# Values in two blocks per unit of an ALiBi attention, and group-wise fills with earlier first loads in a small-head attention

## The diff under test

In the ALiBi attention, the values matmuls of a unit's four query tiles are issued in two blocks (tiles 0 and 3, then 1 and 2) at slots 8 and 9 of the unit instead of four at slots 6 to 9; "turned" holds eight tiles instead of four, and the waits count blocks. TensorE's order in a slot becomes scores, query projection, output projection, turn, key projection, value projection, values. The evictions of the projections move into the slot of their matmul: on ScalarE behind the exponentials and in front of the turned tile's copy, on VectorE the addition to out_sum in front of the turned tile's copy and the low parts behind it.

In the small-head attention the fills are made group by group and waited for by the first load of each group, no longer by the sync engine ahead of everything; the first group's loads are issued before the store of the other heads of batch 0; and the banks of the projections are renumbered, so that the first scores wait only for the banks that they use.

```diff
@@ Projections
-        pe.wait_ge(s["evac"].sem, s["evac"].at(B))
-        pe.wait_ge(self.taken.sem, self.taken.at(B * n_form))
+    def tensor_scores_free(self, pe):
+        last = [n for n in range(B * (len(self.per_b) + 1)) if n % len(self.banks) >= 4]
+        kinds = [divmod(n, len(self.per_b) + 1) for n in last]
+        pe.wait_ge(self.s["evac"].sem, self.s["evac"].at(max(b + 1 for b, kind in kinds if kind == len(self.per_b))))
+        pe.wait_ge(self.taken.sem, self.taken.at(max(b * len(self.per_b) + kind + 1 for b, kind in kinds
+                                                     if kind < len(self.per_b))))
+    def tensor_free(self, pe):
+        pe.wait_ge(self.s["evac"].sem, self.s["evac"].at(B))
+        pe.wait_ge(self.taken.sem, self.taken.at(B * len(self.per_b)))
@@ small_head_attention
-        projections.use(full, hi, lo, rope, [sc_ps[:, n // 2, n % 2] for n in range(4)]
-                        + [st_ps[:, n] for n in range(ST_BANKS)] + [o_ps[:]])
+        projections.use(full, hi, lo, rope, [st_ps[:, n] for n in range(ST_BANKS)] + [o_ps[:]]
+                        + [sc_ps[:, n // 2, n % 2] for n in range(4)])
...
                     projections.store(sp, 0, 0, 4, "store_first")
-                    projections.store(sp, 0, 4, heads, "store0")
                     stored("store_first")
...
                     gi, gp, n = at
+                    if isinstance(n, int) and n < BODY:
+                        sp.wait_ge(s["zeros"].sem, s["zeros"].at(2 * n + 2))
                     sp.wait_ge(s["st"].sem, s["st"].at(TILES * (n - 3)))
...
+                if now == -3:
+                    projections.store(sp, 0, 4, heads, "store0")
...
-            sp.wait_ge(s["zeros"].sem, s["zeros"].at(3))
             steps(sp, step)
...
-            nc.gpsimd.memset(qs[:].bitcast(F32), 0.0).then_inc(s["zeros"].sem, 1)
-            nc.gpsimd.memset(ks[:].bitcast(F32), 1.0).then_inc(s["zeros"].sem, 1)
+            for p in range(BODY):
+                nc.gpsimd.memset(qs[:, p].bitcast(F32), 0.0).then_inc(s["zeros"].sem, 1)
+                nc.gpsimd.memset(ks[:, p].bitcast(F32), 1.0).then_inc(s["zeros"].sem, 1)
...
+                if isinstance(i, int) and i * BODY + p == 0:
+                    projections.tensor_free(pe)
                 for name in ORDER:
...
             projections.tensor(pe)
+            projections.tensor_scores_free(pe)
@@ alibi_attention
-    TURN, VALUES = 4, 6
+    TURN, VALUES = 4, 8
...
-        turned = sb("turned", [P, 4, 2, T], F32)
+        turned = sb("turned", [P, 2 * KT, 2, T], F32)
@@ ScalarE, order in a slot (the instructions themselves are as before)
 out_pair (OUT)
-q_hi (Q + 1), k_hi (K + 1), v_pair (V + 1)
 exponentials of tile j - 1
+q_hi (Q), k_hi (K), v_pair (V)
 turned copy of tile j - TURN (now waits for pv of unit n - 2)
@@ VectorE, order in a slot
-out_sum (OUT + 1), q_lo (Q + 1), k_lo (K + 1)
 biased minimum of tile j
+out_sum (OUT)
 turned copy of tile j - TURN (now waits for pv of unit n - 2)
+q_lo (Q)
 reciprocal of tile j - 1
+k_lo (K)
@@ TensorE
-            def values(at):
-                m, n, qt = at
-                b = n % B
-                if qt == 0:
+            def values(at, block):
+                n, pair, b = at
+                if block == 0:
                     pe.wait_ge(s["vg"].sem, s["vg"].at(n + 1))
                     if n:
                         pe.wait_ge(s["raw"].sem, s["raw"].at(n))
-                name, count = evacuated(m)
-                pe.wait_ge(s[name].sem, s[name].at(count))
-                for kt in range(qt + 1):
-                    for h in range(2):
-                        mm = nc.tensor.matmul(o_ps[half[h], qt * P:(qt + 1) * P], v[:, b, kt, half[h]],
-                                              turned[:, m % 4, h, kt * P:(kt + 1) * P], start=kt == 0, stop=kt == qt)
+                    pe.wait_ge(s["turn_dve"].sem, s["turn_dve"].at((KT - 1) * (n + 1)))
+                    pe.wait_ge(s["turn_act"].sem, s["turn_act"].at(n + 1))
+                for qt in (block, KT - 1 - block):
+                    for kt in range(qt + 1):
+                        for h in range(2):
+                            mm = nc.tensor.matmul(o_ps[half[h], qt * P:(qt + 1) * P], v[:, b, kt, half[h]],
+                                                  turned[:, (KT * n + qt) % (2 * KT), h, kt * P:(kt + 1) * P],
+                                                  start=kt == 0, stop=kt == qt)
                 mm.then_inc(s["pv"].sem, 1)
...
                 if at := tile(j):
                     scores(at)
+                if at := unit(j, Q):
+                    project(at, 0)
+                if at := unit(j, OUT):
+                    output(at)
                 if at := tile(j - TURN):
                     turn(at)
-                if at := unit(j, Q):
-                    project(at, 0)
                 if at := unit(j, K):
                     project(at, 1)
                 if at := unit(j, V):
                     project_v(at)
-                if at := unit(j, OUT):
-                    output(at)
-                if at := tile(j - VALUES):
-                    values(at)
+                for block in range(2):
+                    if at := unit(j, VALUES + block):
+                        values(at, block)
```

More of the change, by code:

```diff
@@ L559, in _ @@
         def _(pool):
-            nc.gpsimd.memset(qs[:].bitcast(F32), 0.0).then_inc(s["zeros"].sem, 1)
-            nc.gpsimd.memset(ks[:].bitcast(F32), 1.0).then_inc(s["zeros"].sem, 1)
+            for p in range(BODY):
+                nc.gpsimd.memset(qs[:, p].bitcast(F32), 0.0).then_inc(s["zeros"].sem, 1)
+                nc.gpsimd.memset(ks[:, p].bitcast(F32), 1.0).then_inc(s["zeros"].sem, 1)
             nc.gpsimd.memset(vg[:], 1.0).then_inc(s["zeros"].sem, 1)
-            pool.wait_ge(s["zeros"].sem, s["zeros"].at(3))
+            pool.wait_ge(s["zeros"].sem, s["zeros"].at(2 * BODY + 1))
             pool.wait_ge(s["evac"].sem, s["evac"].at(B))
@@ L756, in small_head_attention @@
         s["paired"].end(NG)
-    s["zeros"].end(3)
+    s["zeros"].end(2 * BODY + 1)
     projections.end()
@@ L1577, in _ @@
                         act.wait_ge(s["out"].sem, s["out"].at(n - 1))
-                    act.wait_ge(s["pv"].sem, s["pv"].at(KT * (n + 1)))
+                    act.wait_ge(s["pv"].sem, s["pv"].at(2 * (n + 1)))
                     nc.scalar.activation(o_sb[:, n % 2], o_ps[:], ACT.Copy).then_inc(s["raw"].sem, 1)
[L1580 to L1597, removed]
                 if at := tile(j - 1):
@@ L1607, in _ @@
                                              accum_out=sums[:, m % 4, h:h + 1]).then_inc(s["exp"].sem, 1)
+                if at := unit(j, Q):
+                    n, pair, b = at
+                    if n >= 4:
+                        act.wait_ge(s["scores"].sem, s["scores"].at(8 * (n - 3)))
+                    act.wait_ge(s["mm"].sem, s["mm"].at(2 * n + 1))
+                    nc.scalar.activation(qh[:, b], pj[:], ACT.Identity, scale=q_scale[:, pair:pair + 1]
+                                         ).then_inc(s["hi"].sem, 1)
+                if at := unit(j, K):
+                    n, pair, b = at
+                    act.wait_ge(s["mm"].sem, s["mm"].at(2 * n + 2))
+                    nc.scalar.activation(kh[:, b], pj[:], ACT.Copy).then_inc(s["hi"].sem, 1)
+                if at := unit(j, V):
+                    n, pair, b = at
+                    if n >= 4:
+                        act.wait_ge(s["pv"].sem, s["pv"].at(2 * (n - 3)))
+                    act.wait_ge(s["v_mm"].sem, s["v_mm"].at(n + 1))
+                    nc.scalar.activation(v[:, b].rearrange("p t d -> p (t d)"), pj[:], ACT.Copy
+                                         ).then_inc(s["vg"].sem, 1)
                 if (at := tile(j - TURN)) and evacuated(at[0])[0] == "turn_act":
                     m, n, qt = at
+                    if n >= 2:
+                        act.wait_ge(s["pv"].sem, s["pv"].at(2 * (n - 1)))
+                    act.wait_ge(s["turned"].sem, s["turned"].at(m + 1))
                     w = (qt + 1) * P
[L1611 to L1614, removed]
+                    nc.scalar.activation(turned[:, m % (2 * KT), :, 0:w], ring[:, place["turned", m] % 3, :, 0:w], ACT.Copy
                                          ).then_inc(s["turn_act"].sem, 1)
@@ L1636, in _ @@
                     nc.vector.tensor_copy(wh[:, r, :, 0], w_raw[:, r]).then_inc(s["w_hi"].sem, 1)
[L1637 to L1653, removed]
                 if at := tile(j):
@@ L1666, in _ @@
                             accum_out=low[:, m % 4, h:h + 1]).then_inc(s["max"].sem, 1)
+                if at := unit(j, OUT):
+                    n, pair, b = at
+                    dve.wait_ge(s["out"].sem, s["out"].at(n + 1))
+                    if pair == 0:
+                        nc.vector.tensor_copy(acc[:, b], pj[:]).then_inc(s["added"].sem, 1)
+                    else:
```

(18 more changed lines are left out.)

## What the kernel has to compute

```python
# layer 0 (layer 2 adds rotary positions and a difference of two softmaxes)
s = einsum('bhtd,bhsd->bhts', q, k) / scale
e = exp(s - max(s, axis=-1, keepdims=True))
out = einsum('bhts,bhsd->bhtd', e, v) / (sum(e, axis=-1, keepdims=True) + EPS)
out = out @ Wo.T + bo
# layer 1
p = softmax(causal(q @ k.T * SCALE + slope * (key - query)))
out = (p @ v) @ w_out + b_out
```

## Baseline

| what | value |
|---|---|
| time, median of 3 runs | 1898.84 us (1894.63 to 1903.47) |
| the profiled execution's own time | 1905.95 us |
| span of its trace | 1903.3 us, mean granted TensorE clock 0.937 |
| busy over the span | PE 88%, DVE 67%, ACT 62%, POOL 26% |
| 640 to 740 us (ALiBi), busy us of 100 | PE 96.73, DVE 65.06, ACT 62.10, POOL 73.64, clock 1.00 |
| 50 to 70 us (layer 0 attention's start), busy us of 20 | PE 7.24, DVE 7.99, ACT 2.00, clock 0.61 |

### Profiler output for the unedited kernel

How to read it: one execution, slowest core, us unless ns; L and a number is a source line. 1 busy time by engine, 2 the same in 40 slices (tenths; PEclk the granted TensorE clock), 3 DMA queues, 4 the chain that set the end, 5 groups by cost and what they waited for, 6 DMA issues and landing times. The chain is left out here.

```text
span 1903.3 us, 31338 instructions
## 1 busy us (share of the span) xinstructions
PE 1669.3 (88%) x9610; PEld 977.4 (51%) x9610; DVE 1281.4 (67%) x2301; ACT 1189.3 (62%) x2319; POOL 491.7 (26%) x507
## 2 busy tenths in 40 slices
PE   5699987999689999999899977999999957896997
PEld 3233336788456666666578842333333323334786
DVE  2688835677556666666678868888888833515687
ACT  2277776788556666666555534777777765544554
POOL 1000004122157777777333320000000000001222
PEclk8699998999989999999899986999999988987999
DMA  2421001311100000000032113000000000000321
GB/s 105 140 71 35 26 2 34 113 66 55 34 14 4 5 4 4 2 2 1 26 115 90 46 49 121 20 18 18 18 18 18 11 0 1 1 0 26 115 83 44
DMA packets 42248, 73.96 MB, mean 39 GB/s; under 512 B 8524, under 2 KB 23940, under 8 KB 38532
## 3 DMA queue, kind: packets, MB, share of 16 engines
q1 hardware_dynamic: 42140, 72.61, 11.6%
HBM read 57.95 MB, written 13.85 MB: 38 GB/s over the span
## 5 line engine op out<-in xcount | busy, mean ns | idle before, releaser
L601 ACT ACTIVATE probs<-scoresT 128x512 f32<-128x512 f32 x768 | 416.6, 595 | 165.7 <-PE scoresT L699 158.5
L626 DVE TENSOR_REDUCE neg_max<-scores 128x2 f32<-128x1024 f32 x384 | 459.5, 1223 | 83.3 <-PE scores L687 82.2
L1132 PE MATMUL up_ps<-h_parts,w_up_parts 128*128 128x512 f32 x1200 | 304.1, 404 | 7.3 <-DVE hidden L1263 5.1
L1564 POOL TENSOR_SCALAR probs<-probs,recip 128x128 f32<-128x128 f32 (+3 forms) x256 | 274.8, 1086 | 114.9 <-DVE recip L1680 114.5
L1132 PEld LDWEIGHTS up_ps<-h_parts,w_up_parts 128*128 128x128 f32 x1200 | 232.9, 195 | 62.9 <-DVE hidden L1263 6.9
L699 PE MATMUL scoresT<-q_stack,k_stack 64*128 64x512 f32 x768 | 194.7, 504 | 39.2 <-ACT probs L601 38.3
L1274 DVE TENSOR_TENSOR hidden_parts<-hidden,hidden_parts 128x512 fp32r<-128x512 f32 x232 | 162.1, 718 | 75.9 <-ACT hidden_parts L1189 68.8
L710 PE MATMUL values<-probs,v_group 128*32 128x512 f32 x1536 | 208.0, 614 | 0.4 <-ACT probs L601 0.4
L1140 PE MATMUL down_ps<-hidden_parts,w_down_parts 128*128 128x512 f32 x792 | 205.1, 401 | 3.4 <-DVE hidden_parts L1274 3.3
L699 PEld LDWEIGHTS scoresT<-q_stack,k_stack 64*128 64x128 f32 x768 | 73.0, 187 | 255.6 <-ACT probs L601 236.7
L1345 POOL TENSOR_TENSOR acc<-acc,silu_weighted 128x512 f32<-128x512 f32 x88 | 118.0, 1341 | 315.3 <-DVE silu_weighted L1307 315.3
(11 more groups left out here) (248 smaller groups left out, 2267.3 us busy)
## 6 DMA issues: line engine op xcount, KB each, us to landing
weights_of<-scratch_comb SPq DMA_DIRECT2D x25, 1024.0 KB, 4.8
q_stack<-scratch_q SPq DMA_DIRECT2D x32, 96.0 KB
k_stack<-scratch_k SPq DMA_DIRECT2D x32, 96.0 KB
scratch_q<-hi SPq DMA_DIRECT2D x12, 256.0 KB, 2.9
scratch_k<-hi SPq DMA_DIRECT2D x12, 256.0 KB, 3.4
q_stack<-max_parts SPq DMA_DIRECT2D x192, 4.0 KB
q_stack<-scratch_q SPq DMA_DIRECT2D x64, 48.0 KB
k_stack<-scratch_k SPq DMA_DIRECT2D x64, 48.0 KB
```

Of the source, the lines that this page charges most:

```text
L601: nc.scalar.activation(probs[:, kt, j], st_ps[:, (TILES * gp + t) % ST_BANKS], ACT.Exp, scale=scale).then_inc(s["exp"].sem, 1)
L626: nc.vector.tensor_reduce(neg_max[:, gp % 2].rearrange("p (h c) -> p h c", h=2)[:, :, u], sc_ps[:, ring_slot(p, name)], X, ALU.max, negate ...
L1132: mm = nc.tensor.matmul(up_ps[:, n % 4], wup[:, q, w_part, k, t * P:(t + 1) * P], hp[:, h_part, cols(c)], start=w_part + h_part == 0, stop ...
L1564: nc.gpsimd.tensor_scalar(probs[:, n % 2, qt, h, 0:w], probs[:, n % 2, qt, h, 0:w], recip[:, m % 4, h:h + 1], None, ALU.mult).then_inc(s[" ...
```

## On the chip

The edit saved 1.3% of the run time.

The changed kernel takes 1877.82 us (median of 4 runs, 1873.87 to 1879.15), the kernel before 1901.15 us beside it (4 runs): ratio 0.9872, 95% interval 0.9844 to 0.9901, about 24 us less.

A forecast was written before the change was run, and what follows sets the result against it. TensorE was taken to bound the ALiBi stage, 32 units of about 12 us. Savings of 14 us there (0.45 a unit), 8 in layer 0 and 1.5 in layer 2 made about 23 us: 1876 us, range 1865 to 1888.

The forecast's parts named there:

- two values blocks: ALiBi unit: two values blocks in place of four save 0.15 to 0.22 us each, about 0.35 us a unit.
- a shorter wait for q_lo: ALiBi key projection, waiting 0.41 us for q_lo: moving the query projection and its evictions ahead wins back about 0.3 us.
- The new wait at the output projection: ALiBi: output projection follows the second values block with one scores tile between; about 0.15 us of new wait.
- has slack: ALiBi, VectorE: out_sum's addition ahead of the turned copy has slack, as that ring bank is wanted two turns later.
- The feared case: ALiBi: eviction and add exposed every unit, 1.27 us times 32, 41 us against 23 gained, about 1917 us; slower 0.03.
- Layer 0: 8 us forecast: First small-head stage: stores skip the fills' wait, first loads skip the second store; scores start near 54, not 61.69: 8 us.
- Layer 2: 1.5 us forecast: Second small-head stage: VectorE's projection work, ending near 1145.8 us, then binds; some 1.5 us saved.
- filling both score banks early: Second small-head stage: filling both banks before VectorE's steady row maxima, which start at 1148.58, saves some 1.5 us.

## Afterwards

### Why the prediction was right in its sum and wrong in its parts

**The sum.** Forecast were 1876 us and some 23 us less; measured were 1877.82 us and about 24 us less. The stages of the gain were right (ALiBi first, layer 0 second), the terms were not, and that the sum came out is in part luck. For one ALiBi unit the prediction counted 0.35 us saved by two values blocks, 0.3 us by a shorter wait for q_lo, and 0.15 us lost at the output projection; these make 0.50, and it went on with 0.45, 14 us over 32 units. Measured were 0.65 us a unit (12.09 to 11.44). Moving the query projection, with its evictions, alone saved 0.63 us (11.46), about twice what the wait was credited with, and all the rest together 0.02 us where the blocks and the output projection were to give 0.20: one error made up for the other in part.

**The main cause is the key projection's wait for q_lo.** The query projection, the key projection and the evictions share one bank. Before the change the query projection came behind the longest transposes, and ScalarE evicted it behind the 1.03 us copy of that transposed tile. So the low part q_lo, which VectorE makes from the bank and the evicted part, ended only at 711.32 us in the unit looked at, the key projection could load its first weights at 711.38, and TensorE was idle in every unit. The change moves the query projection and its eviction ahead of both. With that move alone, and values in four pieces, output projection and out_sum as before, the kernel fell to a ratio of 0.9902 (0.988 to 0.9925), and the ALiBi scores took 359.1 us instead of 378.4; the whole change has 358.8 us.

**The term that was mis-sized: the wait.** The prediction read the 0.41 us of idle time at the key projection's matmul and credited 0.3 us a unit. From the start of the transposes ahead of it to its own start it took 0.85 us before and 0.19 us with the move alone: 0.66 us. The idle time at the matmul is less than that because, where nothing is awaited, the key projection starts before the transposes end (708.13 and 708.38 us with the move alone). The row closest to the price was the weight load's, which waited 0.65 us a unit for the same q_lo: the first weights could not be loaded either until q_lo was done. The Trainium skill, "TensorE: Matmul & The Clock Gate", Part 2, says that the queue can pull weight loads ahead of running matmuls so that they overlap. The trace agrees where nothing is awaited (first weights at 708.11, while the transposes run until 708.38), and it shows no such overlap behind the wait (first weights 0.05 us after q_lo). The weight load's idle time is not the price by itself: ahead of the output projection it was 8.1 / 22 = 0.37 us in the changed kernel, but cost 0.10 us, because the load that came there before, for the transposes behind the scores, was idle for 4.9 / 20 = 0.25 us as well.

**The step that failed: two blocks save 0.35 us a unit on top of the rest.** The fixed cost of a block is real: a unit's values work took 0.81 + 1.02 + 0.36 + 0.59 = 2.78 us from start to start in four pieces and 1.24 + 1.25 = 2.49 us in two, so 0.29 us, about 0.15 us for each piece saved, the low end of the forecast 0.15 to 0.22. The Trainium skill, "TensorEngine Tiling (Array Packing)", Key Properties, says that changing the tiling mode drains TensorE. A cost of that kind would fit the 0.15 us, though no run here measured a drain by itself. But the pieces were not idle ballast. One of them, 0.59 us long, stood between the query and the key projection and covered q_lo's latency. The two blocks alone made the kernel slower (1.0049, 1.003 to 1.0067), because the key projection then waited 0.99 us instead of 0.41. With the new order around them, taking that piece away brings 0.15 us of the key projection's gap behind the transposes back (0.34 against 0.19 us; its first weights again wait for q_lo's end, 712.82 and 712.77 us), the earlier output projection adds 0.10 us, and the unit is 11.44 us against 11.46 with the query projection's move alone. At the end of the stage, blocks two slots later cost 2 us more: from the last scores to the next norm it takes 898.46 - 880.2 = 18.3 us with the whole change, 902.2 - 886.1 = 16.1 us with the move alone, 16.2 us with the whole new order but four pieces, 16.0 before. The prediction added savings of one schedule without asking which wait the moved work had been hiding.

**The new wait at the output projection** was forecast at 0.15 us and measured 0.10 us: right.

**The addition to out_sum in front of the copy "has slack".** That held for the copy: its ring bank is wanted two turns later, and no wait for it shows. What the prediction did not see is that this place is a condition, not a freedom. With the whole ALiBi part but the addition behind the copy, the query projection waited 0.91 us for the bank, the unit took 12.38 us, and the kernel was slower than before (1.0044, 1.003 to 1.0058). The feared case, eviction and addition both exposed in every unit (1.27 us), did not come about: of the eviction 0.10 us is exposed, and the addition, in front of the copy, frees the bank in time.

**Layer 0: 8 us forecast, 9.5 to 11.0 us found.** The stage fell from 241.8 us (240.3 us as the mean of five kernels traced with this part as before) to 230.8 us. Both stated reasons hold: the stores had waited 5.3 us for the fills (they start 42.24 - 38.81 = 3.4 us after the first projection matmul instead of 47.72 - 39.04 = 8.7 us), and the first loads stood behind a second store. With the fills by group and the second store still in front of the loads the stage took 235.05 us in the trace, so the two are worth about 5 and 4.5 us. The renumbered banks gave nothing here, because the projections were all evicted (51.77 us) before the scores' load had landed. The scores started at 52.40 us, a little before the forecast 54. In the time of the whole kernel the small-head part alone gave 0.9945 (0.9929 to 0.9962); the fills alone gave 1.0002 (0.9989 to 1.0015), which does not show the stage's 5 us, and that stays open.

**Layer 2: 1.5 us forecast, 0.7 us found at the row maxima and next to nothing behind.** (In the other four kernels traced with this part as before, the steady maxima come 27.48 to 28.13 us after the stage's first transfer, so 0.7 us is hardly more than their spread.) The step "filling both score banks early" was wrong: the first two score tiles share one of the two places for scores, because the transposes have the other place, by the order of the program, between them. The second pair waited 5.65 us for the first pair's maximum, which came behind VectorE's projection work. From the stage's first transfer to its last copy of raw values it is 418.2 us before and 418.1 us after.

### What to carry to other kernels

Price a wait of TensorE by the distance from the start of the work ahead of it, against the same distance where nothing is awaited: here 0.85 and 0.19 us, so 0.66. Of the idle times, that of the weight load came closer (0.65 us) than that of the matmul (0.41 us), but where a load is idle without the wait too, it says too much (0.37 us for a cost of 0.10). Before work is gathered into larger blocks, look at what waited behind the pieces: 0.59 us of values work was covering an eviction's latency, and gathering it alone cost time. In a chain through one shared bank, put whatever frees the bank ahead of evictions with slack; and an in-order issuer should send the loads that the first compute needs before the stores that nobody awaits yet.

### What was not expected of the hardware

The setup, unchanged in all eight kernels traced, ends at 35.2 to 39.1 us, where layer 0's projections start, and layer 1's experts, unchanged too, last from 194.0 to 198.8 us; so single traces are compared stage by stage here. The norm behind the ALiBi attention, where layer 1's experts start, shows one source. In its first 10 us the granted clock was 1.00 (2.4 GHz) in the kernel before and 0.83, a mix of 2.4 and 1.2 GHz, in the changed one, although TensorE had been idle 2.62 us ahead of it in both, and in the other six (windows of both kernels; columns: stretch, its length, busy us and instructions of PE, PEld, DVE, ACT, POOL, granted clock, DMA share, GB/s):

```profile
926.50:936.50 10.00, 7.47 (x16) 2.79 (x16) 4.52 (x8) 7.19 (x12) 0.00 (x0) 1.00 0.00 1
```
```profile
898.40:908.40 10.00, 9.07 (x16) 3.43 (x16) 3.04 (x5) 6.49 (x11) 0.00 (x0) 0.83 0.00 1
```

From the norm's first matmul to the first of the router's behind it, these two took 10.7 and 12.3 us, which is 1.6 of the 2.1 us by which the experts lasted longer. The other six kernels had a granted clock of 0.69 to 0.83 over the same 10 us, with the small-head part alone (ALiBi code as before) as well as with ALiBi changes alone, and the length of layer 1's experts goes with it: 194.0 us at 1.00, 196.1 to 196.7 us at 0.83 (four kernels), 197.9 to 198.8 us at 0.69 to 0.73 (three kernels). As either half alone goes with the lower clock, no single part of the change explains it; with one trace of the kernel before it stays open whether its 1.00 was chance.
